# Weights of the first expert blocks by DMA in both expert stages, and the last tokens' Newton steps in one run on VectorE

### What does this kernel compute?

```python
x = x + 0.5 * ffn0(layernorm(x))      # 32 experts of 64, top 4, done densely
x = x + attn0(layernorm(x))           # linear attention
x = x + 0.5 * ffn0(layernorm(x))
x = x + 0.5 * moe(layernorm(x))       # first expert stage
x = x + attn1(layernorm(x))           # softmax attention
x = x + 0.5 * moe(layernorm(x))       # second expert stage

def moe(xt):                          # e = 8 experts, two for each token
    logits = xt @ Wg; gates = softmax(logits)
    idx1, idx2 = the two largest; w1, w2 = their gates, normalised
    xe[idx, pos] = xt                 # tokens sorted by expert
    h = gelu(xe @ W1[e] + b1[e])      # 128 -> 512
    ye = h @ W2[e] + b2[e]            # 512 -> 128
    return w1 * ye[idx1, pos1] + w2 * ye[idx2, pos2]
```

### What was edited?

Both expert stages now have the weights and the bias of their first seven blocks copied by SyncE's DMAs, and VectorE's copies for block 0 of the first stage are gone. The last two of the five starting steps on VectorE and the fourteen of `refine` on GpSimd are replaced by one run of eleven on VectorE and the ordinary step for `kept_nb`. `scale_logits` waits for the steps alone.

```diff
     def scale_logits(dve, S):
-        if S["weave"]:
-            dve.wait_ge(S["step"], NORMS * (NB - 1) + ALONE)
-            dve.wait_ge(S["scaled"], NB)
-        else:
-            dve.wait_ge(S["step"], NORMS * NB)
+        dve.wait_ge(S["step"], NORMS * NB)
...
-                send_rows(pool, k, S, paced, between if first else refine_between)
+                send_rows(pool, k, S, paced, between if first else None)
...
-    ALONE = 5
+    ROUNDS = 3
     def measure_alone(dve, k, n, S):
-        if n < 3:
+        def then(ins):
+            nonlocal refined
+            refined += 1
+            ins.then_inc(S["refined"], 1)
+            dve.wait_ge(S["refined"], refined)
+
+        if n < 3 or n == NORMS - 1:
             measure_step(dve, k, n, S)
             return
-        if n >= ALONE:
+        if n > 3:
             return
...
+        refined = 0
         v, y, z = var[:], rs[:], rt[:]
...
+        dve.wait_ge(S["step"], NORMS * k + n)
+        then(dve.tensor_scalar(z.bitcast(I32), v.bitcast(I32), 1, None, ALU.logical_shift_right))
+        then(dve.tensor_scalar(y.bitcast(I32), z.bitcast(I32), -1.0, float(MAGIC), ALU.mult, ALU.add))
+        for m in range(ROUNDS):
+            then(dve.tensor_tensor(z, y, y, ALU.mult))
+            then(dve.scalar_tensor_tensor(z, z, -0.5, v, ALU.mult, ALU.mult))
+            if m < ROUNDS - 1:
+                then(dve.scalar_tensor_tensor(y, z, 1.5, y, ALU.add, ALU.mult))
+        dve.scalar_tensor_tensor(kept_rs[:, blk(k, BT)], z, 1.5, y, ALU.add, ALU.mult).then_inc(S["step"], NORMS - 4)
...
-        by_dma = BY_DMA if woven else 0
+        by_dma = BY_DMA
...
-            if not woven:
-                act.wait_ge(S["w_up"], 1)
             steps(step, LAGGING)
...
-            def first_weights():
-                dve.wait_ge(before["listed"], 1)
-                now_is[0] = expert(0)
-                up_weights(0, now_is[0])
...
             if not woven:
                 dve.wait_ge(before["sorted"], 1)
-                first_weights()
```

More of the change, by code:

```diff
@@ L1823, in between @@
                     moe_low_down(pool, M, k + 1)
[L1825 to L1830, removed]
             if first:
@@ L1876, in build @@
-    ROUND, ROUNDS = 4, 3
-    def refine(pool, k, n, S):
-        v, y, z = var[:], rs[:], rt[:]
[L1881 to L1901, removed]
+        refined = 0
```

### Where does the old version spend its time?

The page is one execution under the profiler, slowest core; times in us unless marked ns, Lnnn a source line. Parts: engine busy times, 40 slices in busy tenths (PEclk is TensorE's granted clock), DMA queues, the critical chain, the costliest instruction groups (busy, mean ns, idle before and its releaser), DMA issues.

```text
span 1619.2 us, 28241 instructions
## 1 busy us (share of the span) xinstructions
PE 1428.7 (88%) x8284; PEld 1095.0 (68%) x8284; DVE 1347.0 (83%) x3895; ACT 1042.6 (64%) x2322; POOL 852.9 (53%) x701
## 2 busy tenths in 40 slices
PE   5999998897999995999738999999999899969991
PEld 4877877664666663899626667766676666658991
DVE  7799999566777776888869999999999957857887
ACT  7544542364434234899658999999999923368991
POOL 5766663210043445466646666666666405566762
PEclk9999999998999997999859999999999999989995
DMA  9992001000011113222199900000000001254215
GB/s 194 179 182 41 1 6 31 1 1 1 14 33 47 32 47 83 66 76 73 34 212 181 179 12 1 2 1 1 1 1 1 1 3 38 70 174 125 78 51 157
DMA packets 161062, 98.44 MB, mean 61 GB/s; under 512 B 20774, under 2 KB 152183, under 8 KB 160913
## 3 DMA queue, kind: packets, MB, share of 16 engines
q1 hardware_dynamic: 147024, 77.69, 24.5%
q0 software_dynamic: 9664, 16.89, 3.2%
q10 hardware_dynamic: 4224, 2.10, 0.4%
HBM read 31.74 MB, written 60.53 MB: 57 GB/s over the span
## 4 chain that ended last, share of the span: by engine, by line
PE 67%; DVE 12%; ACT 9%; issue 5%; POOL 3%; DMA 3%; SPq 1%; POOLq 0%; DVEq 0%; ACTq 0%
PE psum L1570 9%; PE psum L3247 8%; PE psum L3272 5%; PE psum L705 5%; PE psum L706 4%; PE psum L707 4%; ACT psum L3353 4%; DVE psum L3373 3%; PE psum L3225 2%; PE psum L2675 2%; PE psum L3226 2%; PE psum L3227 2%; PE psum L2677 2%; PE psum L2676 2%; PE psum L2660 2%
## 5 line engine op out<-in xcount | busy, mean ns | idle before, releaser
L3353 ACT ACTIVATE psum<-psum,gate 128x128 f32<-128x128 f32 (+7 forms) x512 | 368.6, 729 | 33.3 <-DVE gate L3373 31.4
L3373 DVE CUSTOM_DVE_ANT_0 psum<-psum,cmask 128x128 f32<-128x128 f32 (+7 forms) x512 | 370.9, 790 | 12.5 <-PE psum L3247 11.3
L705 PE MATMUL psum<-xl,wreg 128*128 128x512 f32 x320 | 173.4, 542 | 2.7 <-ACT psum L3353 1.5
L1570 PE MATMUL psum<-raw_all,w 128*128 128x512 f32 x336 | 171.4, 592 | 1.5 <-DVE raw_all L1733 1.5
L706 PE MATMUL psum<-xh,wreg 128*128 128x512 f32 x320 | 126.4, 395 | 0.0
L707 PE MATMUL psum<-xh,wreg 128*128 128x512 f32 x320 | 126.3, 395 | 0.0
L3247 PE MATMUL psum<-hh,hl 64*128 64x384 f32 (+3 forms) x768 | 113.4, 372 | 13.6 <-ACT psum L3353 13.6
L3247 PE MATMUL psum<-spare_sets_room 64*128 64x384 f32 (+3 forms) x768 | 114.0, 367 | 12.2 <-ACT psum L3353 12.2
L1731 DVE SCALAR_TENSOR_TENSOR raw_all<-psum,hg 128x512 f32<-128x512 f32 x128 | 88.0, 689 | 33.8 <-PE psum L707 31.9
L3247 PEld LDWEIGHTS psum<-hh,hl 64*128 64x128 f32 x768 | 86.4, 190 | 40.8 <-ACT psum L3353 34.2
L3247 PEld LDWEIGHTS psum<-spare_sets_room 64*128 64x128 f32 x768 | 85.3, 184 | 40.3 <-ACT psum L3353 34.9
(11 more groups left out here) (509 smaller groups left out, 4233.2 us busy)
## 6 DMA issues: line engine op xcount, KB each, us to landing
rows<-blank SPq DMA_DIRECT2D x146, 258.0 KB, 7.2
xl<-rows SPq DMA_DIRECT2D x43, 193.5 KB
raw_all<-answers SPq DMA_DIRECT2D x32, 256.0 KB, 4.2
w<-in_L_ffn_W_dram SPq DMA_DIRECT2D x16, 256.0 KB, 3.0
xh<-m_up SPq DMA_DIRECT2D x7, 512.0 KB
xh<-m_dn SPq DMA_DIRECT2D x7, 512.0 KB, 3.3
w<-rows SPq DMA_DIRECT2D x15, 193.5 KB
x<-in_L_attn_x_dram SPq DMA_DIRECT2D x4, 512.0 KB, 5.7
```

The source lines that it names most:

```text
L705: pe.matmul(dst, wh, xl[:, blk(i)], start=start, stop=False)
L1570: pe.matmul(bank(B_OUT[i % 2]), col(dn, j), hidden[:, n % HID, :], start=(j == 0), stop=(j == nf - 1)).then_inc(S["dn_done"], 1)
L3353: return act.activation(src, src, ACT.Exp, bias=kept_at(arg, u, q, a), scale=-1.0, accum_out=kept_at(esum, u, q, a))
L3373: return dve.tensor_tensor_reduce(src, src, mask, 1.0, 3e38, ALU.add, ALU.min, kept_at(arg, u, q, a))
```

### How fast was the old version?

| | us |
|---|---|
| median of 3 runs | 1624.65 (1621.65 to 1626.02) |
| the profiled execution's own time | 1621.07 |
| its span | 1619.2 |

### What was predicted before the run?

It took ScalarE's wait for the mean term (late) and SyncE's weight-and-row loading loop (first expert stage) as the limits: 1624.65 - 8 + 9 = 1625.65, called 1626 us, range 1619 to 1632.

### Faster or slower?

Change in run time: +0.27%.

| | before | after |
|---|---|---|
| median of 20 runs, us | 1624.12 | 1628.28 |
| range, us | 1621.65 to 1628.2 | 1624.63 to 1634.1 |
| ratio after to before | | 1.0027, 95% interval 1.0018 to 1.0036 |
| profiled execution, us (its span) | 1621.07 (1619.2) | 1629.03 (1627.3) |

The change makes the kernel 4.2 us slower. The forecast was 1626 us, range 1619 to 1632, with "within 0.3%" the likeliest. The profiled executions differ by 8.0 us, more than the medians do, so their stretches are read for where the time goes, and the medians for how much.

A forecast was written before the change was run, and what follows sets the result against it.

The forecast's parts named there:

- within 0.3%: Whole kernel: time changes by at most 0.3% either way; chance 0.48, against 0.24 faster and 0.28 slower.
- The late gain: Last token block of the second sort: ScalarE's first row fill starts about 7.5 us earlier; with clock, -8 us.
- The early loss: First seven blocks of the first expert stage: weights by DMA hang on one SyncE queue; +9 us.
- The start: Start of the first expert stage: rows of blocks 1 and 2 queue behind weights; about 3 us lost.
- The five further blocks: First expert stage: five blocks paced by SyncE's load loop, about 1.2 us more each, 6 us.
- The lower clock behind a wait: Late place, last token block of the second sort: less work at a low clock gives perhaps 0.5 us.
- rows queue behind weights: First expert stage's start: rows of blocks 1 and 2 wait behind weights in SyncE's queue, about 3 us.
- VectorE's time freed there buys nothing: First expert stage: TensorE is full at 5.06 us a block, so freeing VectorE from weight copies gains nothing.
- strongest rival: First expert stage: loop closes within 5.06 us, only 3 us lost at its start; 1620 us, no separate chance given.

### Why the prediction came out right, with one term too small

**The cause of the outcome.** The change is two opposite parts. Weights by DMA in the first expert stage cost 12.5 us (alone: ratio 1.0077, 1.0063 to 1.0092). The last block's Newton steps on VectorE give back 8.0 us (alone: 0.9951, 0.9938 to 0.9964). Measured together: 4.2 us slower, 1.0027 (1.0018 to 1.0036). The forecast had +9 and -8 us, 1 us slower. Its range was 13 us wide, and its likeliest answer, within 0.3%, held by a small margin, so part of the hit is luck: one of the two terms was 3.5 us too small.

**The late gain: forecast 8 us, measured 8.0 us.** It was said that ScalarE waits 10 us for the mean term because GpSimd's fourteen small operations lie between its row sends, that VectorE would have it about 7.5 us sooner, and that low clock saved would add 0.5 us. In the traces the fill starts 7.7 us sooner, ScalarE idles 2.38 us instead of 10.03, and the time from the second stage's first row load to the end is 6.1 us shorter in the trace of the whole change. TensorE's wait behind the fill shrank from 9.16 to 0.59 us. In the trace before the granted clock behind that wait was 0.50 from 1434 to 1438 us and 0.80 from 1438 to 1442 us, and in the trace after it was 1.00 from 1438 to 1446 us; how much of the gain this makes was not separated.

**The early loss: forecast 9 us, measured 12.5 us.** This is the term that was mis-sized. The measured 12.5 us (10.2 to 14.9) lie clear of the forecast. The direction and the place were right: SyncE must issue up weights, bias, down weights and the next rows one after the other, it may issue a block's up weights only when the up products two blocks before have freed their place, and 7.2 us pass from that issue to TensorE's turning of the next rows (671.65 to 678.88), more than the 5.06 us of a block; the forecast had 7.3 us, counted from the end of the up products. Three things were off, and the third bears on the other two:

- The start was put at 3 us and is 5.0 us: with only blocks 0 and 1 by DMA the kernel took 1620.47 us, 1.0031 of the one with none. TensorE waits 2.5 us more there, close to the 3 us; the rest is the clock, 0.50 behind a wait of 3.24 us.
- The five further blocks were put at 1.2 us each and cost 1.5 each, 7.5 us in all. The rows that the forecast read gave 1.5 themselves: 6.6 us from turn to turn in the second stage against 5.06 us in the first. It took 1.2 and gave no reason.
- The lower clock behind a wait was counted as part of the late gain and not as part of the early loss. TensorE waits 8.8 us more than before in this stretch, but the eight steps between the turns of its first nine blocks are 13.9 us longer (49.03 against 35.16 us). After waits of 2.13 and 2.46 us the granted clock was 0.57 and 0.62 over the next 4 to 4.5 us, where before it was 1.00; two blocks without any wait took 6.35 and 6.46 us in place of 5.06. At the start of the stage the clock was 0.50 behind a wait of 3.12 us, which took 2.3 us more. So the waits alone, 8.8 us, come to the 9 us of the forecast, and what it left out is the clock's price, up to 5.1 us in this trace. By the Trainium skill ("TensorE: Matmul & The Clock Gate", Part 1) the clock falls to 1.2 GHz when the engine has been idle; the trace agrees for these three waits, and behind one of 1.77 us the block took 5.12 us.

**One reading of the loop has fallen.** The forecast told the loop as "rows queue behind weights". With the rows issued ahead of the weights the kernel took 1628.85 us (1.0031), no faster: TensorE then waited 4.1 us for down weights and 2.5 us for up weights and bias. So the place of the rows in the queue is not the cause: in either order what is issued last comes late. How the loss divides between the time of issuing and the time of landing stays open. With half the weights' bytes (the low parts left out) both became shorter, 3.35 in place of 4.02 us and 2.8 in place of 3.2 us, and 4.7 of the 12.5 us came back. With SyncE's second read of the expert's number taken out only issuing became shorter, by 0.8 us, and about 1.3 us came back, which the intervals do not tell from nothing. Two rivals were not tried: weights issued from another engine's queue, and a third place for weights in SBUF, so that SyncE need not wait for the up products of two blocks before.

"VectorE's time freed there buys nothing" held: VectorE is 6.2 us less busy in the whole kernel, and from the turn of block 2 on none of the steps read in the first stage takes less than 5.12 us, where before it was 5.06.

The forecast's strongest rival was that with undisturbed queues the loop closes within 5.06 us and only 3 us at the start are lost (1620 us). It did not come: in no variant with seven blocks by DMA did the eight steps take under 42 us, where VectorE's copies take 35.

### What carries over to other kernels?

Before a copy goes from a compute engine with time to spare to a DMA, add up the loop from the moment its place comes free: every issue of that queue up to the last load needed, and the landing, here 4.0 + 3.2 us against a block of 5.06 us. What it exceeds the block by was waited for here at every second block, as each wait gave the next round a start ahead. VectorE did the same copies in about 1.7 us a block (0.97 for the up and 0.75 for the down weights in the trace before) and did not keep TensorE waiting for more than 0.5 us. Then add the clock: here TensorE paid about 1.3 us more behind waits of 2.13 and 2.46 us, and 2.3 us at the start of the stage behind one of 3.12 us. And small dependent operations that another engine waits for were better in one run on one engine than between the sends of another: eleven took 2.2 us in one run (1436.65 to 1438.86), while fourteen took 8.4 us (1424.11 to 1432.51) in the gaps.

### What did the runs show of the hardware?

A copy within SBUF of 512 KB took 3.3 us from issue to landing, one of 256 KB 2.4 us (medians of the down weights, from the DMA issues of the kernel after and of the one with half the bytes, 646 to 695 us):

```profile
xh<-m_dn SPq DMA_DIRECT2D x7, 512.0 KB, 3.3
```

```profile
xh<-m_dn SPq DMA_DIRECT2D x7, 256.0 KB, 2.4
```

Half the bytes save 0.9 us of 3.3. If the time is a fixed part and one in proportion to the bytes, an estimate from these two is 1.5 us fixed and 1.8 us for 512 KB, with other transfers under way beside them. The Trainium skill ("DMA: Bandwidth & Descriptors", Anatomy of one DMA) has 2.0 us and bytes over 436 GB/s for a DMA issued by GpSimd, from which an estimate is 3.2 and 2.6 us; these SyncE copies come close. The same section says that DMA engines do not wait on semaphores, the issuing sequencer does; the trace agrees, the up weights of block 4 leaving at 671.65 only when TensorE's up products of block 2 have ended, with everything behind them in SyncE's queue held as long.

SyncE needs 5.1 us to issue one block's rows, up weights, bias and down weights when nothing holds it (rows at 650.83 and at 655.92 in the kernel after), the reading of the row's and the experts' numbers between them included, as long as TensorE's whole block. I had not expected a queue that only issues to be full.
